# A transformer tower with routed experts: x1 rows stored ahead of four weight loads, the weighing in another order, and eight idle matmuls between the steps of the last two token tiles

## What was changed

SyncE stores the x1 rows of the first six tiles, then issues the last four loads of W2, then stores the last two tiles; before, a load stood in front of each of the first four stores. In the weighing, the 32 matmuls are the same, but consecutive ones now write partitions 0 to 63 and 64 to 127 of PSUM in turn; before, four in a row wrote the same half. `keep_busy(n)` issues n matmuls of 512 columns (128x128 weights) into PSUM bank 1, whose results nothing reads; eight are put between the steps of tiles 6 and 7.

```diff
+            for t in range(FIRST):
+                rows_kept(t)
             sp.wait_ge(S["o_mm"], NT)
-            for t in range(NT):
-                if t < 4:
-                    w2_load(t)
+            for e in range(4):
+                w2_load(e)
+            for t in range(FIRST, NT):
                 rows_kept(t)
...
             def weigh_values(t):
                 pe.wait_ge(S[f"vbd_in{t % 2}"], 16 * 4 * (t // 2 + 1))
                 pe.wait_ge(S["pT_ready"], t + 1)
-                for hg in range(4):
-                    c = hg % 2 * 2 + hg // 2
-                    for j in range(4):
-                        col = hg // 2 * P + 32 * j
+                for half in range(2):
+                    for n in range(8):
+                        j, hg = n // 2, 2 * half + n % 2
+                        c = hg % 2 * 2 + half
+                        col = half * P + 32 * j
                         mm = pe.matmul(ps[64 * (hg % 2):64 * (hg % 2) + 64, 5, col:col + 32],
                                        vbd[t % 2][:, j * 256 + hg * 64:j * 256 + hg * 64 + 64],
                                        pT[:, c * P + 32 * j:c * P + 32 * j + 32], start=True, stop=True)
...
+            def keep_busy(n):
+
+                for _ in range(n):
+                    pe.matmul(bank(1), ident, wo_f[:, :, :].rearrange("p c n -> p (c n)"), start=True, stop=True)
...
-            scores(6); gates(5); turn_ropes(7); early_counts(); scores(7); turn_probs(6); weigh_values(6)
-            early_map(0); early_map(1); attn_out(6); turn_probs(7); weigh_values(7); attn_out(7); early_rows(0)
+            scores(6); gates(5); turn_ropes(7); early_counts(); scores(7); keep_busy(3); turn_probs(6); keep_busy(1); weigh_values(6); keep_busy(1)
+            early_map(0); early_map(1); attn_out(6); keep_busy(1); turn_probs(7); weigh_values(7); keep_busy(1); attn_out(7); keep_busy(1); early_rows(0)
```

## The program it belongs to

```python
h = tok(x, W, b)                                  # 1024 tokens x 256, from 16x16x3 patches
h = h + attn(layernorm(h), ...)                   # gated delta rule, 4 heads
h = h + ffn(layernorm(h), ...)                    # the block below

# ffn: softmax attention of 16 heads of 16, then 8 experts, 2 chosen for each token
attn = softmax(einsum('bhqd,bhkd->bhqk', q, k) / sqrt(HD))
ao = einsum('bhqk,bhkd->bhqd', attn, v)           # the weighing of the values
x1 = layernorm(x + ao @ Wo + bo, g1, be1)
topk_p, topk_i = top_k(softmax(x1 @ Wg + bg), 2)
h = gelu(einsum('bsd,edf->bsef', x1, W1) + b1)
y = einsum('bsef,efd->bsed', h, W2) + b2
out = layernorm(x1 + sum_of_the_two_chosen(y), g2, be2)
```

## The kernel as it stood

| | before |
|---|---|
| time, median of 3 runs (lowest to highest) | 417.48 us (416.93 to 419.11) |
| profiled execution | 420.18 us, span 418.4 us |
| TensorE matmul busy | 371.1 us, 89% |
| VectorE, ScalarE, GpSimd busy | 221.8, 143.3, 143.1 us |
| chain that ended last | TensorE 68%, VectorE 11%, DMA 9% |
| mean granted clock of TensorE | 0.939 of full speed |

### Profiler output for the unedited kernel

How to read it: one execution, slowest core, us unless ns; L and a number is a source line. 1 busy time by engine, 2 the same in 40 slices (tenths; PEclk the granted TensorE clock), 3 DMA queues, 4 the chain that set the end, 5 groups by cost and what they waited for, 6 DMA issues and landing times.

```text
span 418.4 us, 7892 instructions
## 1 busy us (share of the span) xinstructions
PE 371.1 (89%) x2647; PEld 305.6 (73%) x2648; DVE 221.8 (53%) x588; ACT 143.3 (34%) x387; POOL 143.1 (34%) x189
## 2 busy tenths in 40 slices
PE   3899999968789999963579999899999999999994
PEld 2775574556567788641459987799999999999983
DVE  3542258436777878829853786423323232422596
ACT  2255417331435555342115243223233232423210
POOL 5021114146843665531244203205342432220012
PEclk9999999988989999985559999989999999999998
DMA  7996030150435557747901104301111111110332
GB/s 241 362 156 226 2 53 2 25 144 23 126 49 169 140 160 219 224 128 229 360 27 39 52 4 48 51 5 37 38 38 38 38 38 38 32 31 27 121 119 75
DMA packets 59668, 41.13 MB, mean 98 GB/s; under 512 B 35355, under 2 KB 54638, under 8 KB 59638
## 3 DMA queue, kind: packets, MB, share of 16 engines
q1 hardware_dynamic: 57462, 34.98, 29.8%
q0 software_dynamic: 2176, 5.77, 5.6%
HBM read 31.92 MB, written 8.82 MB: 97 GB/s over the span
## 4 chain that ended last, share of the span: by engine, by line
PE 68%; DVE 11%; DMA 9%; SPq 4%; issue 3%; ACT 3%; POOL 1%; DVEq 0%; POOLq 0%; ACTq 0%
PE ps L1116 16%; PE ps L1144 15%; PE ps L857 13%; PE ps L839 5%; PE ps L944 3%; PE ps L1014 3%; DMA values<-wv_a 3%; DMA sq<-mixture_x,slot_tok 2%; PE ps L933 2%; PE ps L926 1%; DMA w<-in_x 1%; PE ps L828 1%; SPq L406 1%; DMA w<-choices_y 1%; PE ps L1100 1%
## 5 line engine op out<-in xcount | busy, mean ns | idle before, releaser
L757 ACT ACTIVATE work<-ps,cols 128x128 f32<-128x128 f32 x184 | 49.9, 382 | 106.1 <-PE ps L1116 106.1
L1144 PE MATMUL ps<-w,work 128*128 x368 | 83.4, 380 | 0.6 <-DVE work L1684 0.5
L1144 PEld LDWEIGHTS ps<-w,work 128*128 128x128 f32 x368 | 68.3, 190 | 9.5 <-issue 1.1
L465 POOL TENSOR_TENSOR misc<-misc 128x1 f32<-128x1 f32 (+2 forms) x40 | 28.4, 714 | 77.1 <-DVE misc L1255 36.9
L576 POOL DMA_INDIRECT choices_y<-work,slot_row x21 | 21.0, 999 | 76.4 <-DVE work L1684 62.1
L1116 PE MATMUL ps<-xgT,work 128*128 128x128 f32 x352 | 41.2, 275 | 0.2 <-issue 0.2
L1116 PEld LDWEIGHTS ps<-xgT,work 128*128 128x128 f32 x352 | 40.8, 192 | 0.7 <-issue 0.3
L1116 PE MATMUL ps<-xgT,wqk_a 128*128 128x128 f32 x192 | 39.0, 286 | 1.2 <-DVE wv_a L1651 1.0
L1672 DVE COPY xgT<-ps 128x256 f32<-128x256 f32 x23 | 9.7, 423 | 57.1 <-PE ps L1100 56.9
L1116 PE MATMUL ps<-xgT,wv_a 128*128 128x128 f32 x192 | 38.6, 284 | 0.0
L568 POOL DMA_INDIRECT sq<-mixture_x,slot_tok x23 | 23.7, 1030 | 41.6 <-PE ps L1100 35.0
(11 more groups left out here) (261 smaller groups left out, 640.1 us busy)
## 6 DMA issues: line engine op xcount, KB each, us to landing
w<-in_L_ffn_W SPq DMA_DIRECT2D x16, 1024.0 KB, 7.8
w<-in_x SPq DMA_DIRECT2D x6, 512.0 KB, 7.4
choices_y<-w SPq DMA_DIRECT2D x1, 2048.0 KB
w<-choices_y SPq DMA_DIRECT2D x8, 256.0 KB, 4.9
values<-wv_a SPq DMA_DIRECT2D x32, 32.0 KB, 4.0
work<-values SPq DMA_DIRECT2D x32, 32.0 KB, 2.5
mixture_x<-x SPq DMA_DIRECT2D x8, 128.0 KB, 7.8
out<-w SPq DMA_DIRECT2D x8, 128.0 KB, 1.7
```

The source lines that it names most:

```text
L465: pool.tensor_tensor(dst, src, negh[:, 0:n], ALU.pow).then_inc(S[sem], 1)
L757: last = act.activation(gT[u][:, f * P:(f + 1) * P], bank(2 * u + f // 4, f % 4 * P, f % 4 * P + P), ACT.Gelu, bias=cols[:, ds(e * FC + (B ...
L1144: mm = pe.matmul(bank(7 if last else 4, 0, D), gT[u][:, f * P:(f + 1) * P], w2[:, ds(e * (FC * D) + f * D, D)], start=(f == 0), stop=(f == ...
```

## A guess before measuring

TensorE was taken to bound the kernel, at a clock of 0.50 in tiles 6 and 7; 3.6 us from weighings plus 1.5 us from clock and idle matmuls came off 417.48, giving 412.4 us, range 407.5 to 418.0.

## Measured

Change in run time: -0.85%.

| | before | changed |
|---|---|---|
| median of 20 runs (lowest to highest) | 418.40 us (414.98 to 425.01) | 414.91 us (409.97 to 421.51) |
| ratio of the times | 1 | 0.9915, 95% interval 0.9889 to 0.9941 |
| profiled execution, span | 418.4 us | 412.8 us |
| mean granted clock of TensorE | 0.939 | 0.955 |

The change makes the kernel 0.85% faster, some 3.6 us. The profiled executions are 5.6 us apart, more than the ratio says, so the traces are used here for where time went, and the ratios for how much.

The account below looks back on a forecast made before the run.

Parts of the forecast that it names:

- the clock rises about 10 us earlier, worth 1.5 us net: Tiles 6 and 7: gaps closed by idle matmuls raise TensorE's clock before 220 us, 9 us of work halves; some 1.5 us gained.
- an idle matmul of 512 columns costs at most 1.0 us at half clock: Tiles 6 and 7: size inferred from four 256-column projections in 2.08 us; five more idle matmuls make 5 us.
- the 2.5 us of gaps: Between steps of tiles 6 and 7: about 2.5 of the five idle matmuls' 5 us fall into idle gaps.
- the strongest way to the slower side: Clock stays at 0.50 despite idle matmuls and alternation saves nothing: 417.5 + 2.5 = 420.0 us; chance of slower 0.13.
- a weighing goes from 1.36 to 0.95 us at full clock and loses 0.6 us at half clock: Weighing of values: alternating halves overlap load and matmul better, 0.4 us less for each of six, 0.6 for the last two.
- all eight weighings lie on the path, 3.6 us: Chain of waits: all eight shortened weighings lie on it, so 2.4 and 1.2 us, some 3.6 us, come off.
- the stores in front change little: x1 row stores before W2 loads: little change, as the gathered tile was turned at 217.31 us with no idle time before.

## Afterwards

### Why the time came out near the prediction, and where its parts did not

**The main cause of the outcome is TensorE's clock.** In the kernel before, TensorE idled 6.11 us after the last scores and then ran the steps of the last two token tiles at a granted clock of 0.50 (1.2 of 2.4 GHz) from 190 to 220 us. With eight idle matmuls in there, the clock was at 1.00 from about 198 us on. The idle matmuls alone, with nothing else changed, gave a ratio of 0.9917 (0.9882 to 0.9952), and the full change 0.9915 (0.9889 to 0.9941). The table has the tail stretch, from the masks of the last scores (those of tile 7) to the first `up` of a slot tile, in one profiled execution each; the ratio of the times; and the median, over a kernel's executions, of the mean granted clock:

| kernel | tail stretch, us | ratio to before | granted clock |
|---|---|---|---|
| before | 23.56 | 1 | 0.942 |
| stores in front, alone | 23.57 | 1.0005 | 0.940 |
| alternating order, alone | 22.63 | 0.9957 | 0.940 |
| all but the five idle matmuls between the steps | 22.17 | 0.9963 | 0.950 |
| all but the three idle matmuls after the scores | 21.40 | 0.9968 | 0.950 |
| eight idle matmuls, alone | 21.39 | 0.9917 | 0.966 |
| eight idle matmuls and stores in front | 20.62 | 0.9902 | 0.967 |
| the full change | 20.15 | 0.9915 | 0.963 |

The clock goes with the idle matmuls in every line and not with the two orders. The wait itself stayed: from the masks to the turning of tile 6's probabilities it was 7.74 us in the kernel before and in the changed one. In the profiled executions the tail stretch gave 3.41 of the 5.6 us between the kernel before and the changed one, and 0.88 us more came right behind it, where the first up tile (`up` of the first slot tile) found the clock at 1.00 already and took 3.81 us instead of 4.71.

The page "TensorE: Matmul & The Clock Gate" of the Trainium skill, section "What's actually happening", says that the slow clock is the default and that activity of the array releases it. The traces agree: 0.50 and 1.00 are the levels that the stretches settle at, and matmuls whose result nobody reads released the clock as well as useful ones.

**Direction and total.** The forecast was 412.4 us from 417.48, 5.1 us less, in a range of 407.5 to 418.0. Measured was 414.91 against 418.40 us, and by the ratio 0.85% or 3.6 us less. The direction was right and the size was too large by 1.5 us. That the total came so near is partly luck, since two errors offset each other: the alternation was to bring 3.6 us and brought 1.8 alone, with nothing that the times show once the clock was up, while the idle matmuls were to bring 1.5 and brought 3.5.

**Step: the clock rises about 10 us earlier, worth 1.5 us net.** That idle matmuls raise the clock was right; where they do it and both sizes were wrong. The forecast had the rise come from the closed gaps between the steps. The clock rose 22 us earlier, near 198 us and not 210. The three idle matmuls in the long wait were taken as harmless and no more; they are what has the clock up when tile 6's steps begin. Without them it rose near 207 us, and the ratio was 0.9968 (0.9942 to 0.9994); without the other five it rose near 198 us, fell back before 202 us, and the ratio was 0.9963 (0.9942 to 0.9984). The idle matmuls alone brought 0.83%, 3.5 us, where 1.5 us was forecast.

**Step: an idle matmul of 512 columns costs at most 1.0 us at half clock.** This was mis-sized. The row with four records of 256 columns in 2.08 us was read as four matmuls; it is one projection of two matmuls, as the code of `project` shows, and each matmul leaves two records. The 512-column matmul took 1.71 us at half clock and 0.86 us at full. If the clock had stayed down, the five between the steps would have cost 5 times 1.7 less the 2.5 us of gaps, 6 us and not 2.5: the strongest way to the slower side was underpriced. It didn't happen, since the clock came up. At the full clock they were not free either: the changed kernel's chain, shown below under the step on the eight weighings, has the last idle matmul (L1029) with its whole 0.86 us in front of the turning of the slot tile, whose gather had been issued at 206.94 us; the gathers of that stretch landed 2.8 to 3.6 us after their issue. No run leaves out this one alone.

**Step: a weighing goes from 1.36 to 0.95 us at full clock and loses 0.6 us at half clock.** Right in kind, too large in size. With alternating halves a weighing took 1.05 us, and at half clock 1.93 us instead of 2.41. The 42 ns of the forecast are per record: the 32 records are 16 matmuls, so a matmul went from 85 ns to 66.

**Step: all eight weighings lie on the path, 3.6 us.** This failed. In the kernel before, seven of the eight were on the chain; that of tile 5 (175.84 us) ran beside the store of the values, on which the chain went. In the changed kernel only four are left on it, those at 148.56, 159.99, 166.52 and 208.07 us. In place of the first two it ran through ScalarE (125.50 to 126.69 us) and through VectorE and GpSimd (134.93 to 139.17 us). In place of tile 6's it ran through VectorE, which worked without a break from the last scores to 206.54 us on softmax and on the routing of the early slots, and reached the output of tile 6 only then (chain of the changed kernel; L1578 is routing, L1434 adds the projection of tile 6 to x):

```profile
204.77 0.90 DVE wo_a L1578
...
206.10 0.44 DVE x L1434
...
206.67 0.64 PE ps L1006 x4
...
208.07 1.12 PE ps L1017 x32
209.19 1.05 PE ps L1029 x2
...
211.11 0.86 PE ps L1029 x2
```

From the first `mixed_values` step on the chain (124.56 us before, 124.31 after) to the V projection of tile 6 the time went from 46.69 to 45.93 us: five weighings were each some 0.31 us shorter, 1.55 us in all, and 0.76 us arrived. In the last two tiles the alternation was worth 0.93 us at half clock (22.63 against 23.56 us), and 0.47 us with the clock up (20.15 against 20.62 us). Alone it gave a ratio of 0.9957 (0.9921 to 0.9993), some 1.8 us. Whether it adds to the total once the clock is up can't be seen in the times, 0.9902 (0.9868 to 0.9936) without it and 0.9915 with it; only the stretches show it.

The page "TensorE: Matmul & The Clock Gate" of the Trainium skill, section "Part 3: Packing small matmuls — row/col tiling", says that a weight load overlaps a running matmul only where the row groups differ. Here all matmuls use all 128 rows and differ in the column half alone, and alternating the halves still took 42 ns for each record down to 33. That the load is what overlaps is my reading; the runs show the shorter time, not its mechanism.

**Step: the stores in front change little.** True alone, ratio 1.0005 (0.9961 to 1.0049). The reason given, that the turned slot tile had no idle time before it, held only at the old pace. Once the clock was up, the gather became the last to arrive: with the idle matmuls and the old order, a store needed 7.80 us to land behind the W2 loads and TensorE stood idle 0.56 us for the gather; with the stores in front the tail stretch was 0.77 us shorter in the profiled executions.

**Where part of the gain went.** In the profiled execution of the changed kernel, TensorE waited for a gathered slot tile near 261 us (1.27 us idle), as it did in the kernel before near 268 us (1.50 us idle), and from 263 us on ran at a clock of 0.51 for 7 us, against 0.58 for 4 us in the kernel before; from the issue of that gather to the next `down` (the experts' second matmuls) on the chain it took 18.75 instead of 17.37 us, 1.4 us given back, which the forecast had no term for. Less the gather's own 8.7 to 9.9 us, the same stretch took 7.8 us in five of the eight kernels profiled (before, stores alone, alternation alone, idle matmuls with stores, three idle matmuls), 9.4 us in the changed kernel, and 6.2 us in two (the idle matmuls alone and the last five), where the clock didn't fall at all. An idle time of 1.00 us before the turning cost the clock in one of them (three idle matmuls), one of 1.06 us in another (the idle matmuls alone) did not. So what such a wait costs differs, by up to 3.2 us. Which of it is chance and which goes with the kernel, one profile of each doesn't tell; it stays open. The stretch between 171 and 195 us, before the masks of the last scores, where the clock also falls and rises, is of the same kind: it took 22.4 to 25.3 us over the eight, and its 1.3 us less in the changed kernel is not put down to any part of the change.

### What to carry to other kernels

Where the in-order stream of TensorE runs out of other tiles' work, look at the granted clock of that stretch before shortening its steps: here an output projection took 2.08 us at the low clock and 1.11 at the full one. Idle matmuls have to do two things, bring the clock up inside the wait that nothing else can use and keep it up through the short waits between dependent steps; with only the three, or only the five, the kernel gained 0.37% and 0.32%, no more than the alternating order in it gave alone (0.43%). Each idle matmul in front of work that waits for nothing costs its full time, 0.86 us here. A chain of waits read before the change says what is on the path at the old pace: of seven weighings on it, four were left. Then ask which transfer comes last at the new pace: a reordering of stores worth nothing alone saved 0.8 us in that stretch of one profiled execution once TensorE was faster.

### What the runs showed of the hardware

- In the changed kernel the clock rose at about 198 us, behind matmuls without a gap since 192.7 us. With only the three idle matmuls it was back at 0.50 before 202 us, behind idle times of 1.49 and 0.77 us with a turning step of 0.66 us between them. In the changed kernel, 1.36 us idle and the same step were followed by an idle matmul, and the clock stayed at 1.00.
- A float32 matmul leaves two records here, a float32 transpose one (the two transposes that turn a slot tile have two); a matmul of 512 columns occupies 0.86 us at full clock and 1.71 us at half.
- 16 float32 matmuls of 128x64 weights and 32 columns (32 records) took 1.36 us at the full clock when four in a row wrote the same PSUM half, and 1.05 us when consecutive ones wrote different halves.
